# Attention heads of a fused transformer program: a value tile projected behind every fourth product of the maxima, where it was every third

## The chip, the cores and the metric

The program runs on one core of a Trainium2 chip, as one launch. The metric is the device time of the launch in microseconds, here written us.

## What is computed

The input is a sequence of 2048 tokens of width 256, with a second sequence of 1601 tokens (the context) and a condition vector. Four layers follow one another: self-attention, cross-attention and a feed-forward part; cross-attention alone; a layer that gathers evidence from the context and routes among three experts; and again self-attention, cross-attention and a feed-forward part. All is in float32. The five multi-head attentions concern us here; each is, with 16 heads of width 16:

```python
def _attn(q, k, v):
    scale = 1.0 / math.sqrt(HEAD_DIM)
    scores = jnp.einsum('bqhd,bkhd->bhqk', q, k) * scale
    w = jax.nn.softmax(scores, axis=-1)
    out = jnp.einsum('bhqk,bkhd->bqhd', w, v)
    B, Lq = (out.shape[0], out.shape[1])
    return out.reshape(B, Lq, D_MODEL)
```

Two of the five have 2048 keys (self-attention), three have 1601 (cross-attention). The values come from one more projection, `v = source @ W` with or without a bias.

## The kernel before

Every attention is one block of the program (`attention_phase`). Its work is cut into 16 units: a unit is 4 heads (`HG`) by 512 queries. The softmax needs the greatest score of each query before the first exponential. So the scores are made twice: once with queries on the partitions for the maxima (a "product of the maxima", `take_piece`, line 785 for 512 keys and line 789 for the last 65 keys), which VectorE reduces (lines 943 and 946), and a second time with keys on the partitions (`score`, line 811), with the maximum already subtracted by way of two additional rows of the queries. ScalarE takes the exponential (line 908), and the products with the values follow (`weigh`, line 825).

With 2048 keys a unit has 64 products of the maxima and 16 tiles of values (`KT`); with 1601 keys it has 52 products and 13 tiles, so always `PER_UNIT == HG * KT`. Before the first exponential of an attention, TensorE issues `FIRST = PER_UNIT + LEAD` products, 82 or 70: all of unit 0 and `LEAD` = 18 of unit 1. I call this stretch, from the first product to the first `score`, the head of the attention. There are five heads, one after another in the program, each between a projection phase and the long main part of its attention.

Into the head the value tiles are projected as well (`project_v`, line 835: two matrix products in full float32, each of which stands as two records in the trace, so one tile has four). ScalarE copies each tile out of PSUM (line 890), and in the three attentions that have a bias for the values GpSimd adds it (line 968). TensorE executes strictly in the order in which the code issues:

- A product writes one of 4 banks (`mxp`) and waits until product n - 4 has been reduced: `pe.wait_ge(s_mt.sem, s_mt.at(n - 3))`. In the head VectorE reduces products in pairs (`step = HALVES`), (0, 1), (2, 3) and so on, and takes a pair once both are there. So TensorE can be two pairs ahead of the end of a reduction, and no more.
- A value tile goes to one of 3 banks (`scores`) and waits for the copy of the tile three before.
- After product `PER_UNIT + TURN_LEAD` (8 into unit 1) TensorE waits for all tiles to be copied and turns the maxima of unit 0 (line 799). They are written to memory and loaded back as the two rows of the queries.

Of the kernel before, what the change touches and what calls it, by code (L numbers as in the profile page):

```python
# [27 lines left out]
HG = 4  # L28
# [660 lines left out]
def attention_phase(nc, m, nk, masked, values, operands):  # L689
# [9 lines left out]
    KT = -(-nk // P)  # L699
# [18 lines left out]
    with ExitStack() as ctx:  # L718
# [54 lines left out]
        def _(pe):  # L773
            def take_piece(n):

                what, u, i, qt, part, e = stream[n]
                g = u % NG
                rows = slice(HALF_ROWS * e, HALF_ROWS * e + MAX_ROW)
                pe.wait_ge(s_mt.sem, s_mt.at(n - 3))
                if n == u * PER_UNIT:  # L780
                    pe.wait_ge(s_q[u % QRING].sem, s_q[u % QRING].at(16 * LOADS * (u // QRING + 1)))
                    pe.wait_ge(s_k[g // 2].sem, s_k[g // 2].at(16 * LOADS))
                if what == "part":
                    key, width = whole[part]
                    last = pe.matmul(mxp[:, n % 4, 0:width], qst[rows, u % QRING, i, qt * P:(qt + 1) * P],  # L785
                                     kst[rows, g, i, key:key + width], start=True, stop=True)
                else:
                    for t in range(QT):
                        last = pe.matmul(mxp[:, n % 4, t * rest:(t + 1) * rest],  # L789
                                         qst[rows, u % QRING, i, t * P:(t + 1) * P],  # L790
                                         kst[rows, g, i, rest_key:nk], start=True, stop=True)
                last.then_inc(s_mx.sem, 1)

            def turn(u):

                r = turn_turn(u)
                pe.wait_ge(s_m2.sem, s_m2.at(u + 1))
                pe.wait_ge(s_p.sem, s_p.at(r - 2))
                pe.transpose(scores[0:PARTS * items, r % 3, 0:P],
                             mcols[:, u % 2, :, :].rearrange("p a n -> p (a n)").bitcast(F32), m.ident[:, :]  # L800
                             ).then_inc(s_st.sem, 1)
# [29 lines left out]
            def project_v(t):  # L831
                pe.wait_ge(s_tk.sem, s_tk.at(t - 2))
                r = tile_rows(nk, t)
                for k in range(KD):
                    last = pe.matmul(scores[0:r, t % 3, 0:D], v_src[:, k, t * P:t * P + r], vw[:, k, :],  # L835
                                     start=(k == 0), stop=(k == KD - 1))
                last.then_inc(s_pr.sem, 1)
# [3 lines left out]
            t = 0  # L841
            for n in range(FIRST):
                if n == PER_UNIT + TURN_LEAD:
                    pe.wait_ge(s_tk.sem, s_tk.at(KT))
                    turn(0)
                take_piece(n)
                if n % 3 == 2 and t < KT:
                    project_v(t)
                    t += 1
            assert t == KT  # L850
# [3 lines left out]
            n, h = FIRST, 0  # L854
# [1176 lines left out]
```

## Time and profile before

| | |
|---|---|
| median of 3 runs | 4400.55 us (4389.74 to 4403.58) |
| the profiled execution, its own time | 4393.13 us |
| its span, first to last instruction | 4391.3 us |
| TensorE busy | 3958.3 us (90%) |
| VectorE busy | 3388.1 us (77%) |
| ScalarE busy | 2883.5 us (66%) |
| mean granted TensorE clock | 0.955 of full |
| the five heads together | 265.31 us (6.0% of the span) |

The busy shares are averages over stages with different limits, so they say little about a head. A head is read from its own stretch of the timeline: which engine starts late, and after whom.

### The profile page before, as it was taken

The page shows a single profiled execution, that of the slowest core. Times are in us where ns is not written, and L with a number is a line of the kernel's source. Part 1 is how long each engine was busy: PE and PEld are TensorE (multiplying, and loading weights), DVE is VectorE, ACT ScalarE, POOL GpSimd, SP SyncE. Part 2 cuts the span into 40 slices and gives each one's busy share as a digit, 9 for nine tenths or more (in the row PEclk, how much of TensorE's full clock was granted, in tenths as well). Part 3 has the DMA queues.
Part 4 walks back from the last instruction along what each step waited for, and adds up shares of the span by engine and source line. Part 5 has one row for each costly group of instructions (what it writes and reads, how often), then busy time and mean ns, then how long its engine had stood idle before and what let it go on. Part 6 is the DMA issues. An engine that isn't in the chain of part 4 may idle for free. (4 is left out here: it accounts for less than half of the span.)

```text
span 4391.3 us, 73220 instructions
## 1 busy us (share of the span) xinstructions
PE 3958.3 (90%) x28512; PEld 1942.5 (44%) x28512; DVE 3388.1 (77%) x5997; ACT 2883.5 (66%) x5460; POOL 245.6 (6%) x192
## 2 busy tenths in 40 slices
PE   5799999879999897999988999879999987999988
PEld 3333333433333483333346678733333343333347
DVE  5899999479999557999943324469999946999954
ACT  2388888528888633888852323318888861888864
POOL 2000000100000111000010000020000012000012
PEclk8899999979999998999998989979999997999999
DMA  5200000130000003000000010040000004000000
GB/s 176 94 13 13 9 13 9 45 110 13 17 13 13 24 25 112 17 13 14 13 12 30 1 41 1 11 145 9 13 13 12 10 20 136 13 13 16 14 16 29
DMA packets 79367, 143.90 MB, mean 33 GB/s; under 512 B 15629, under 2 KB 33614, under 8 KB 76715
## 3 DMA queue, kind: packets, MB, share of 16 engines
q1 hardware_dynamic: 71144, 119.66, 8.5%
q10 hardware_dynamic: 7878, 19.57, 1.6%
q8 instruction: 225, 3.69, 0.3%
q14 instruction: 120, 0.98, 0.1%
HBM read 94.90 MB, written 44.27 MB: 32 GB/s over the span
## 5 line engine op out<-in xcount | busy, mean ns | idle before, releaser
L943 DVE TENSOR_REDUCE at_mpart<-at_mxp 128x1 f32<-128x512 f32 (+1 forms) x4174 | 2669.1, 705 | 137.4 <-PE at_mxp L785 125.9
L908 ACT ACTIVATE at_probs<-at_scores 128x512 f32<-128x512 f32 (+1 forms) x4377 | 2327.0, 603 | 340.8 <-PE at_scores L811 328.0
L785 PE MATMUL at_mxp<-kst,qst 62*128 62x512 f32 x4352 | 1470.5, 451 | 98.9 <-PEq L474 60.1
L811 PE MATMUL at_scores<-qst,kst 64*128 64x512 f32 (+1 forms) x4377 | 1465.5, 436 | 0.4 <-ACT at_probs L908 0.4
L825 PE MATMUL at_acc<-at_probs,at_vst 128*32 128x256 f32 (+3 forms) x13320 | 1326.3, 470 | 141.6 <-ACT at_probs L908 117.2
L811 PEld LDWEIGHTS at_scores<-qst,kst 64*128 64x128 f32 (+1 forms) x4377 | 687.9, 184 | 970.0 <-ACT at_probs L908 851.4
L785 PEld LDWEIGHTS at_mxp<-kst,qst 62*128 62x128 f32 x4352 | 672.9, 190 | 178.6 <-DVE at_mpart L943 89.7
L825 PEld LDWEIGHTS at_acc<-at_probs,at_vst 128*32 128x32 f32 (+1 forms) x13320 | 264.4, 108 | 723.6 <-ACT at_probs L908 392.9
L1092 DVE RECIPROCAL op_rd<-op_po 128x16 f32<-128x16 f32 x80 | 18.7, 234 | 209.8 <-PE op_po L1045 209.5
L1786 DVE TENSOR_TENSOR ex_hid_low<-ctxT,ex_hid_high 128x512 fp32r<-128x512 f32 x56 | 38.7, 691 | 139.0 <-ACT ex_hid_high L1721 139.0
L890 ACT COPY at_vst<-at_scores 128x256 f32<-128x256 f32 (+1 forms) x71 | 26.5, 373 | 179.2 <-PE at_scores L835 179.2
L388 POOL TENSOR_SCALAR nm_xn<-x_sb,x_mean_var,nm_rstd 128x256 f32<-128x256 f32 x32 | 41.9, 1319 | 1789.2 <-DVE nm_rstd L369 1789.2
L524 PE MATMUL pj_ps<-attn,w 128*128 128x512 f32 x256 | 126.0, 637 | 17.2 <-DVE attn L560 11.9
L1717 ACT ACTIVATE ctxT<-ex_pu,mod 128x512 f32<-128x512 f32 x56 | 38.5, 688 | 139.4 <-PE ex_pu L1680 121.1
L1256 DVE TENSOR_TENSOR ff_hid_low<-ff_hid,ff_hid_high 128x512 fp32r<-128x512 f32 x64 | 47.2, 738 | 102.2 <-ACT ff_hid_high L1243 102.0
L1236 ACT ACTIVATE ff_hid<-ff_pu,mod 128x512 f32<-128x512 f32 x64 | 44.2, 690 | 103.2 <-PE ff_pu L1195 103.2
L1083 ACT COPY op_aT<-op_pt 128x256 f32<-128x256 f32 x80 | 29.8, 373 | 104.3 <-PE op_pt L1053 104.3
L1443 ACT ACTIVATE ev_probs<-ev_ps,ev_nb 128x1601 f32<-128x1601 f32 x16 | 25.5, 1597 | 104.1 <-DVE ev_nb L1413 104.1
L908 ACT ACTIVATE at_probs<-at_mxp 128x512 f32<-128x512 f32 (+1 forms) x167 | 93.5, 763 | 0.0
L1378 PE MATMUL ev_po<-ev_probsT,v_sb 128*128 128x512 f32 (+1 forms) x208 | 92.4, 597 | 0.7 <-ACT ev_probsT L1429 0.7
L789 PE MATMUL at_mxp<-kst,qst 62*128 62x66 f32 x768 | 88.6, 269 | 3.9 <-DVE at_mpart L943 3.8
L1062 PE MATMUL op_py<-op_w,op_aT 128*128 128x256 f32 x320 | 84.5, 390 | 5.7 <-POOL op_bb L1031 5.1
(233 smaller groups left out, 3808.8 us busy)
## 6 DMA issues: line engine op xcount, KB each, us to landing
q_parts<-pj_parts SPq DMA_DIRECT2D x40, 512.0 KB, 3.9
qst<-q_parts SPq DMA_DIRECT2D x300, 64.0 KB
k_parts<-pj_parts SPq DMA_DIRECT2D x34, 512.0 KB, 3.3
qst<-q_parts SPq DMA_DIRECT2D x300, 32.0 KB
kst<-k_parts ACTq DMA_DIRECT2D x12, 400.2 KB
kst<-k_parts SPq DMA_DIRECT2D x12, 400.2 KB
kst<-k_parts ACTq DMA_DIRECT2D x8, 512.0 KB
kst<-k_parts SPq DMA_DIRECT2D x8, 512.0 KB
```

Of the source, the lines that this page charges most:

```text
L388: nc.gpsimd.tensor_scalar(xn[:, t, :], m.x[:, t, :], m.x_mean_var[:, t, 0:1], rstd[:, t:t + 1], ALU.subtract, ALU.mult).then_inc(s_np.sem, 1)
L524: last = pe.matmul(ps[:, i % 4, 0:n], w[k], x[k], start=(k == 0), stop=(k == KD - 1))
L785: last = pe.matmul(mxp[:, n % 4, 0:width], qst[rows, u % QRING, i, qt * P:(qt + 1) * P], kst[rows, g, i, key:key + width], start=True, sto ...
L789: last = pe.matmul(mxp[:, n % 4, t * rest:(t + 1) * rest], qst[rows, u % QRING, i, t * P:(t + 1) * P], kst[rows, g, i, rest_key:nk], start ...
L811: return pe.matmul(score_bank(h)[0:r, :], kst[rows, U % NG, j // 2, s * P:s * P + r], qst[rows, U % QRING, j // 2, :], start=True, stop=True)
L825: last = pe.matmul(acc[32 * j:32 * j + 2 * DH, queries], vst[0:r, s, g * HG + j, :], probs[0:r, G % 2, j, queries], start=(s == 0 and q0 = ...
L908: nc.scalar.activation(probs[0:r, G % 2, order[h], :], score_bank(h)[0:r, :], ACT.Exp, scale=1.0 / DH ** 0.5).then_inc(s_p.sem, 1)
L943: nc.vector.reduce_max(mpart[:, u % 2, e:e + step, i * QT + qt, part], mxp[:, n % 4:n % 4 + step, 0:whole[part][1]], AX).then_inc(s_mt.sem ...
L1062: last = pe.matmul(py[:, t % 2, 0:D], aT[:, t % 2, k, :], w[:, k, :], start=(k == 0), stop=(k == KD - 1))
L1236: nc.scalar.activation(hid[:, i % RG, :], pu[:, i % RU, :], ACT.Gelu, bias=cols(m.mod, b1_col + f)).then_inc(s_g.sem, 1)
L1256: nc.vector.tensor_tensor(hr[1][:, i % RG, :], hid[:, i % RG, :], hr[0][:, i % RG, :].bitcast(F32), ALU.subtract).then_inc(s_hl.sem, 1)
L1378: last = pe.matmul(po[:, k, :], m.v[0:r, kt, k * P:(k + 1) * P], probsT[0:r, c % 2, kt, :], start=(kt == 0), stop=(kt == NC2 - 1))
```

## The change

One condition in the TensorE program changes. A value tile follows a product when `n % 4 == 3`, where it did when `n % 3 == 2`. In a head with 16 tiles the last tile moves from product 47 to product 63, in one with 13 tiles from product 38 to product 51, the last product of unit 0. How many products, tiles and reductions there are stays, and nothing else moves: the order on VectorE, ScalarE, SyncE and GpSimd is the same in both programs.

```diff
@@ -844,7 +844,7 @@
                     pe.wait_ge(s_tk.sem, s_tk.at(KT))
                     turn(0)
                 take_piece(n)
-                if n % 3 == 2 and t < KT:
+                if n % HG == HG - 1 and t < KT:
                     project_v(t)
                     t += 1
             assert t == KT
```

On TensorE, at the end of the first head (L785 is a product of the maxima, L835 a value tile, L799 the turn of the maxima):

```order
 L835 MATMUL at_scores<-v_weights,attn 128x256 x2
-L785 MATMUL at_mxp<-kst,qst 128x512 x3
+L785 MATMUL at_mxp<-kst,qst 128x512 x4
 L835 MATMUL at_scores<-v_weights,attn 128x256 x2
-L785 MATMUL at_mxp<-kst,qst 128x512 x24
+L785 MATMUL at_mxp<-kst,qst 128x512 x8
 L799 MATMUL at_scores<-ident_sb,at_mcols 32x128
 L785 MATMUL at_mxp<-kst,qst 128x512 x10
```

Behind the last value tile 34 products of the head stood alone; now 18 do.

On TensorE, near the start of the second head, which has 1601 keys (L789 is a product of the last 65 keys, four instructions each, so x8 is one pair):

```order
-L785 MATMUL at_mxp<-kst,qst 128x512 x3
+L785 MATMUL at_mxp<-kst,qst 128x512 x4
 L835 MATMUL at_scores<-v_weights,ctxT 128x256 x2
 L789 MATMUL at_mxp<-kst,qst 128x66 x8
-L785 MATMUL at_mxp<-kst,qst 128x512
+L785 MATMUL at_mxp<-kst,qst 128x512 x2
 L835 MATMUL at_scores<-v_weights,ctxT 128x256 x2
```

Before, a value tile stands by turns behind the first and behind the second product of a pair; in the changed program it stands behind a whole pair always, behind every second one.

## Rows read from the trace of the kernel before

**Rows 1.** Page, first lines: busy time, share of the span, instructions.
```profile
PE 3958.3 (90%) x28512; PEld 1942.5 (44%) x28512; DVE 3388.1 (77%) x5997; ACT 2883.5 (66%) x5460; POOL 245.6 (6%) x192
```
**Rows 2.** Windows, one per head, each from its first product to its first score.
```profile
core 0: us, PE busy (x) PEld busy (x) DVE busy (x) ACT busy (x) POOL busy (x), PEclk, DMA share, GB/s
134.68:190.74 56.06, 45.04 (x147) 22.16 (x148) 46.03 (x43) 6.22 (x17) 3.32 (x1) 0.80 0.29 71
914.01:966.47 52.46, 45.27 (x141) 23.68 (x142) 37.82 (x37) 5.10 (x14) 3.32 (x1) 0.66 0.24 63
1678.03:1727.44 49.41, 41.24 (x142) 21.46 (x142) 37.73 (x37) 5.10 (x14) 12.79 (x14) 0.74 0.25 67
2903.75:2963.52 59.77, 49.66 (x148) 24.73 (x148) 46.27 (x43) 6.22 (x17) 14.99 (x17) 0.73 0.27 67
3681.29:3728.90 47.61, 39.02 (x141) 20.16 (x142) 37.54 (x37) 5.10 (x14) 12.68 (x14) 0.79 0.27 69
sum 265.31, PE 220.22 PEld 112.20 DVE 205.40 ACT 27.73 POOL 47.12; mean PE 44.04 PEld 22.44 DVE 41.08 ACT 5.55 POOL 9.42
```
**Rows 3.** Timeline of TensorE, first head: start, us, engine, line, count, idle before.
```profile
145.61 0.49 PE L785 MATMUL at_mxp<-kst,qst 62*128 62x512 f32 x1 [0.63 <-DVE at_mpart L943]
146.03 1.13 PE L835 MATMUL at_scores<-v_weights,attn 128*128 128x256 f32 x4
147.10 0.72 PE L785 MATMUL at_mxp<-kst,qst 62*128 62x512 f32 x3
147.74 1.13 PE L835 MATMUL at_scores<-v_weights,attn 128*128 128x256 f32 x4
148.97 0.50 PE L785 MATMUL at_mxp<-kst,qst 62*128 62x512 f32 x2
150.10 0.50 PE L785 MATMUL at_mxp<-kst,qst 62*128 62x512 f32 x1 [0.63 <-DVE at_mpart L943]
```
**Rows 4.** Timeline of VectorE, first head.
```profile
143.20 3.49 DVE L943 TENSOR_REDUCE at_mpart<-at_mxp 128x2 f32<-128x1024 f32 x3 [0.97 <-PE at_mxp L785]
147.69 3.49 DVE L943 TENSOR_REDUCE at_mpart<-at_mxp 128x2 f32<-128x1024 f32 x3 [1.00 <-PE at_mxp L785]
...
170.18 12.54 DVE L943 TENSOR_REDUCE at_mpart<-at_mxp 128x2 f32<-128x1024 f32 x11 [1.01 <-PE at_mxp L785]
```
**Rows 5.** Timeline of TensorE, second head, first stretch.
```profile
917.14 1.22 PE L785 MATMUL at_mxp<-kst,qst 62*128 62x512 f32 x3
918.29 2.07 PE L835 MATMUL at_scores<-v_weights,ctxT 128*128 128x256 f32 x4
920.29 1.22 PE L785 MATMUL at_mxp<-kst,qst 62*128 62x512 f32 x3
```
**Rows 6.** Windows of 2.5 us where the clock rises, heads 1 to 5.
```profile
137.50:140.00 2.50, 2.50 (x7) 1.43 (x7) 1.30 (x2) 0.38 (x1) 0.50 (x1) 0.56 1.01 213
932.50:935.00 2.50, 2.50 (x7) 1.18 (x6) 1.67 (x2) 0.37 (x1) 0.00 (x0) 0.50 0.00 0
935.00:937.50 2.50, 2.50 (x11) 1.35 (x9) 1.60 (x2) 0.37 (x1) 0.00 (x0) 1.00 0.00 0
1687.50:1690.00 2.50, 2.50 (x8) 1.42 (x7) 1.65 (x2) 0.37 (x1) 0.73 (x1) 0.63 0.52 181
2920.50:2923.00 2.50, 2.30 (x8) 1.33 (x7) 2.50 (x3) 0.37 (x1) 0.62 (x2) 0.79 0.50 175
3686.00:3688.50 2.50, 2.17 (x9) 1.14 (x9) 2.50 (x3) 0.37 (x1) 0.73 (x1) 0.97 1.10 238
```
**Rows 7.** Timeline of TensorE, first head, behind the last value tile.
```profile
173.73 0.72 PE L785 MATMUL at_mxp<-kst,qst 62*128 62x512 f32 x2 [0.62 <-DVE at_mpart L943]
174.86 0.79 PE L785 MATMUL at_mxp<-kst,qst 62*128 62x512 f32 x2 [0.41 <-DVE at_mpart L943]
```
**Rows 8.** Timeline of ScalarE and GpSimd: early exponentials; a bias in the third head.
```profile
198.11 1.58 ACT L908 ACTIVATE at_probs<-at_scores 128x512 f32<-128x512 f32 x3 [1.77 <-PE at_scores L811]
...
1708.03 0.73 POOL L968 TENSOR_TENSOR at_vst<-at_vst,v_bias 128x256 f32<-128x256 f32 x1 [0.98 <-ACT at_vst L890]
```

## The prediction

> **What bounds the kernel now.** I read the page first: TensorE is busy for 90% of the span and VectorE for 77% [rows 1], but the edit touches only five short stretches, so the page alone can't price it. The windows over the five heads come second [rows 2]: they take 265.31 us together, of which VectorE works 205.40 and TensorE shows 220.22. Neither is full, so in a head the two wait for each other. Nothing can hide a head: the first exponential needs the maxima of a whole unit, and TensorE issues the scores behind all the products in its own order. What a head gets shorter, the program gets shorter.
>
> The timeline of the first head shows the wait. From 147.10 on TensorE issues three products, a value tile, two products, and then waits 0.63 us for a reduction, issues one product and the next tile [rows 3]. VectorE runs three pairs in a row, 3.49 us, then stands idle 1.00 us for a product, every time [rows 4]. The period is 147.69 - 143.20 = 4.49 us for six products and two tiles. The reason is where every other tile stands: in the middle of a pair. TensorE is let go at 150.10 by the reduction that frees two banks, issues the first product of a pair into one of them, and must then do a tile (1.07 us, from 146.03 to 147.10 one period earlier) before that pair's second product. VectorE needs both products, and has at that moment only one pair, 1.13 us of work, left.
>
> Behind the last tile VectorE is never idle: 11 pairs in 12.54 us, spaced by one pair per issue of TensorE, 174.86 - 173.73 = 1.13 us [rows 4, 7]. So 1.13 us per pair, 0.565 per product, is the floor of a head, and the tiles raise a head above it.
>
> The clock makes two regimes. The second head runs 21.0 us at a granted clock of 0.50, the 1.2 GHz level, and then goes to 1.00, which is 2.4 GHz [rows 6]. At half clock the period of three products and a tile is 920.29 - 917.14 = 3.15 us, with no idle time on TensorE: three products take 918.29 - 917.14 = 1.15 us and the tile 2.00 [rows 5]. One more product is 512 columns at 1.2 GHz, 0.43 us, a little over a third of the 1.15. Here TensorE is the bound.
>
> How long each head is cold follows from the window in which the clock rises: with a share of 0.56 in 137.50 to 140.00 it rose 0.30 us before the end, and likewise for the others [rows 6]. That gives 139.70 - 134.68 = 5.0 us, 935.00 - 914.01 = 21.0, 1689.35 - 1678.03 = 11.3, 2921.55 - 2903.75 = 17.8 and 3686.15 - 3681.29 = 4.9, together C = 60 us.
>
> **The change part by part.** Nothing is removed or added: 71 tiles (16, 13, 13, 16, 13), 382 products (two heads of 82, three of 70), all reductions, copies and DMAs stay. What changes is which products the tiles lie beside.
>
> *Before, priced by the model.* A warm tile with its three products costs 4.49/2 = 2.25; a cold one 3.15; products behind the last tile 0.565 each, 34 in two heads and 31 in three, 161 in all. In the cold 60 us lie 60/3.15 = 19.0 tiles. Sum: 60 + (71 - 19.0) x 2.25 + 161 x 0.565 = 60 + 116.9 + 91.0 = 267.9 us, against the 265.3 measured [rows 2]. The model is 1% high, so differences of it can be used.
>
> *After, warm.* A tile now stands behind two whole pairs, A and B. Follow one path from the start of B's reduction: the reduction 1.13; to the release of the next product 0.15 (pair C of [rows 4] ends at 147.69 + 2 x 1.13 = 149.95, the product starts at 150.10 [rows 3]); the two products 0.43 and 0.21 up to the tile (145.61 to 146.03, and 147.10 to 147.74 for three); the tile 1.07; then the two products of A, 0.21 for the first and 0.59 from the start of the second to VectorE's start (147.10 to 147.69 [rows 3, 4]); A's reduction 1.13, behind which B's starts. That is 1.13 + 0.15 + 0.64 + 1.07 + 0.80 + 1.13 = 4.92 us, and it spans two periods, because TensorE may run two pairs ahead. So 2.46 us per four products and a tile, where VectorE's floor is 4 x 0.565 = 2.26. The trace of before has no such pattern, so I bound it: from below by the floor 2.26, from above by the case in which a tile costs over the floor what it costs now, 2.25 - 1.70 = 0.55, hence 2.81. I take 2.46, since each of its terms is a row.
>
> *After, cold.* One product more at full occupation of TensorE: 3.15 + 0.43 = 3.58. VectorE needs only 2.26 in that time, so TensorE stays the bound.
>
> *After, behind the last tile.* 18 products in each head, 90 in all: 90 x 0.565 = 50.9. The turn at product 8 of unit 1 comes four pairs behind the last tile, 4.5 us, and the tile's copy takes 0.37 of that; the bias takes 0.73 us per tile [rows 8] against 2.46 between tiles, and must be ready only by the first score, nine pairs or 10 us later. These cost nothing, as long as that distance of 10 us stands. The queries of unit 1 are wanted earlier now, about 41 us into the first head where it was 46; the DMA share of the window at 932.50, 18 us into the second head, is already 0.00 [rows 6], so they too are free.
>
> *Sum with the same 60 us cold.* 60/3.58 = 16.8 tiles are cold, so 60 + (71 - 16.8) x 2.46 + 50.9 = 60 + 133.4 + 50.9 = 244.3 us. Against 267.9 that is **23.6 us less**: about 5.5 per head with 16 tiles, 4.2 with 13. With 2.26 in place of 2.46 it would be 34 less, with 2.81 it would be 5 more.
>
> From the profiled execution's 4393.1 this gives 4369.5; from the median of the runs, 7.4 us above it, 4377.0. The profiled one lies within the spread of the three, so I take the middle: **4373 us**. 0.3% of the time, 13 us, is about what a measurement of this kernel can tell from no change.
>
> **The rivals.**
>
> *Warm stalls as now, or longer cold stretches: within 0.3%.* The cold stretches differ from 4.9 to 21.0 us though TensorE does the same in each from its first product on, and I can't derive their length. In the model a cold microsecond costs 1 - 2.46/3.58 = 0.31 us. If C grew from 60 to 93 us, 10 us more of the saving would be gone and 13 left; the same happens if a tile's warm period came out at 2.64. For it: a tile is a smaller share of a cold period after (2.00 of 3.58, before of 3.15). Against: TensorE is without a gap in both, and the rise came in all five heads. Result some 4385 to 4400.
>
> *The clock stays at half through the heads: slower.* Behind the last tile two products, which took 0.50 us [rows 3], take 0.72 at 173.73 and 0.79 from 174.86 on [rows 7]: the clock has fallen. The first head's mean clock of 0.80 [rows 2] means 22.4 us at half, which is the 5.0 of its start and all the 17.4 up to the first score, though TensorE's gap there is only 0.41 us per pair. If four products between tiles were enough to keep it down, a head would be bound by TensorE at 3.58: 71 x 3.58 + 50.9 = 305.1 us, 37 us more than 267.9, some 4434. It decides at C = 135 us, beyond which the change loses. Against it: warm, the new order leaves TensorE fewer gaps, not more. Its work per period is 6 x 0.21 + 2 x 1.07 = 3.4 of 4.49 us now (76%) and 8 x 0.21 + 2.14 = 3.8 of 4.92 after (78%).
> A sentence of the Trainium skill stands on each side of this. "TensorE: Matmul & The Clock Gate", in its section on a second failure mode, psum-queue depth-cycling, says that short idles between groups of matmuls that cycle through PSUM banks can make the clock fall and rise again; by that rule this rival would come true in the warm part. The trace so far shows gaps of 0.63 us every 4.49 us with the clock at 1.00 throughout, so it does not agree here. The same page, in Part 1, says that sustained activity releases the throttle; the second head, busy without a gap for 21.0 us at 0.50, shows that this can take far longer than in the first.
>
> *Given back behind the head.* The first scores run at half clock too, and ScalarE waits 1.77 us there at 198.11 [rows 8]. If the rise came one such wait later in each head, 9 us go and 15 stay: still faster, 4382.
>
> *More than forecast.* If VectorE never waits when warm (2.26), or the cold stretches shrink to 5 us each (35 x 0.31 = 11 us), 34 us are saved: 4362.
>
> **How the numbers follow.** The forecast with its neighbours that are faster by over 13 us: 0.80 (the sum itself 0.60, given back 0.08, more than forecast 0.12). Within 13 us: 0.13. Slower by over 13: 0.07, of which the clock rival 0.05. The range leaves out the slower rival and the outermost of both ends: 4356 (34 us off the profiled execution is 4359, and a little of run to run) to 4392 (half of the within case).
>
> **What would show it.** In the trace after: a warm period in which VectorE reduces two or four pairs in a row with an idle time of 0.2 to 0.5 us once in four pairs, where it was 1.00 in three; TensorE's period 4.92 for eight products; heads of about 50.5, 48.5, 45, 54.5 and 43 us; nine pairs without a gap behind the last tile; and the main parts as long as before. I am wrong if VectorE idles behind every tile for over 0.5 us, or if the clock rises later than 21 us into the heads.

## The result, and the profile after

The changed kernel takes 4346.49 us (median of 4 runs, 4344.96 to 4350.14), the kernel before 4395.18 (median of 4). The ratio is 0.9889, with a 95% interval of 0.9868 to 0.991. It is faster by 49 us or 1.1%, about twice the 23.6 us that I forecast, and 10 us below the low end of my range.

The windows over the five heads of the changed kernel, each from its first product of the maxima to its first score:

```profile
core 0: us, PE busy (x) PEld busy (x) DVE busy (x) ACT busy (x) POOL busy (x), PEclk, DMA share, GB/s
132.09:179.52 47.43, 39.22 (x147) 20.04 (x148) 45.50 (x43) 6.21 (x17) 3.32 (x1) 0.90 0.33 84
905.89:946.11 40.22, 33.63 (x141) 18.09 (x142) 37.29 (x37) 5.09 (x14) 3.32 (x1) 0.88 0.31 83
1657.40:1697.81 40.41, 33.53 (x142) 17.96 (x142) 37.28 (x37) 5.09 (x14) 12.80 (x14) 0.88 0.31 82
2875.78:2924.44 48.66, 40.98 (x148) 20.88 (x148) 45.58 (x43) 6.21 (x17) 15.00 (x17) 0.85 0.32 82
3643.41:3683.65 40.24, 33.66 (x142) 18.09 (x142) 37.30 (x37) 5.09 (x14) 12.70 (x14) 0.88 0.31 82
sum 216.96, PE 181.02 PEld 95.06 DVE 202.94 ACT 27.69 POOL 47.15; mean PE 36.20 PEld 19.01 DVE 40.59 ACT 5.54 POOL 9.43
```

Against [rows 2] the heads have gone from 265.31 to 216.96 us, 48.4 less. That is all of the gain. VectorE works as long as before (202.94 against 205.40), TensorE shows 39 us less, and the mean clock in a head, which was 0.66 to 0.80, is 0.85 to 0.90. The rest of the span is 4391.3 - 265.31 = 4126.0 before and 4346.2 - 216.96 = 4129.2 after, so nothing was won there.

TensorE at the start of the first head of the changed kernel, to be held against [rows 3] and [rows 5]:

```profile
132.09 1.22 PE L785 MATMUL at_mxp<-kst,qst 62*128 62x512 f32 x4 [11.01 <-PEq L474]
133.24 2.07 PE L835 MATMUL at_scores<-v_weights,attn 128*128 128x256 f32 x4
135.25 1.06 PE L785 MATMUL at_mxp<-kst,qst 62*128 62x512 f32 x4
136.23 1.13 PE L835 MATMUL at_scores<-v_weights,attn 128*128 128x256 f32 x4
...
140.86 0.50 PE L785 MATMUL at_mxp<-kst,qst 62*128 62x512 f32 x2 [0.27 <-DVE at_mpart L943]
141.29 1.13 PE L835 MATMUL at_scores<-v_weights,attn 128*128 128x256 f32 x4
142.35 0.49 PE L785 MATMUL at_mxp<-kst,qst 62*128 62x512 f32 x2
143.14 0.50 PE L785 MATMUL at_mxp<-kst,qst 62*128 62x512 f32 x2 [0.30 <-DVE at_mpart L943]
```

Three things are to be seen. Four cold products and a tile take 135.25 - 132.09 = 3.16 us, as long as three and a tile did. A warm pair takes 0.50 us, and the tile starts 0.43 behind the pair's start (140.86 to 141.29), practically as behind a single product (146.03 - 145.61 = 0.42 in [rows 3]). And the warm period is 143.14 - 140.86 = 2.28 us (2.27 over the whole head), the floor of two reductions of 1.13 us.

VectorE in the same head, which answers to [rows 4]:

```profile
133.03 2.36 DVE L943 TENSOR_REDUCE at_mpart<-at_mxp 128x2 f32<-128x1024 f32 x2 [5.97 <-PE at_mxp L785]
136.18 35.32 DVE L943 TENSOR_REDUCE at_mpart<-at_mxp 128x2 f32<-128x1024 f32 x31 [0.80 <-PE at_mxp L785]
```

It runs 31 pairs on end; the 1.00 us gap behind every third pair is gone.

The windows of 2.5 us in which the clock rises in that head:

```profile
132.09:134.59 2.50, 2.50 (x7) 1.67 (x8) 1.56 (x2) 0.00 (x0) 2.50 (x1) 0.50 0.51 134
134.59:137.09 2.50, 2.50 (x10) 1.18 (x9) 1.70 (x2) 0.37 (x1) 0.82 (x1) 0.72 1.14 246
137.09:139.59 2.50, 1.77 (x9) 0.88 (x8) 2.50 (x4) 0.37 (x1) 0.00 (x0) 1.00 1.02 216
```

I measured the cold start of each head in windows of 1 us: 3.9, 4.9, 4.3, 7.9 and 4.9 us, 25.9 together, where [rows 6] gave 60.

### The profile page after: what moved, and what is told of

Read it like the earlier page. It is cut to its first block and busy times, and to the rows that moved or that the text cites. A ratio compares the mean times of both kernels' runs of the same rounds, so it can differ in the third digit from the quotient of the medians.

```text
span 4346.2 us, 73220 instructions
## 1 busy us (share of the span) xinstructions
PE 3919.5 (90%) x28512; PEld 1924.4 (44%) x28512; DVE 3385.7 (78%) x5997; ACT 2882.8 (66%) x5460; POOL 245.4 (6%) x192
## 5 line engine op out<-in xcount | busy, mean ns | idle before, releaser
L785 PE MATMUL at_mxp<-kst,qst 62*128 62x512 f32 x4352 | 1445.2, 445 | 89.2 <-PEq L474 59.2
L785 PEld LDWEIGHTS at_mxp<-kst,qst 62*128 62x128 f32 x4352 | 663.3, 188 | 158.1 <-issue 80.6
L1786 DVE TENSOR_TENSOR ex_hid_low<-ctxT,ex_hid_high 128x512 fp32r<-128x512 f32 x56 | 38.7, 691 | 138.9 <-ACT ex_hid_high L1721 138.9
L620 ACT CAST pj_parts<-attn 128x512 fp32r<-128x512 f32 (+1 forms) x48 | 28.1, 587 | 92.3 <-DMA q_parts<-pj_parts 34.9
```

## The experiments

All kernels ran beside runs of the kernel before, whose medians lay between 4389.9 and 4395.2 us; each ratio is against the runs beside it. Heads are the sum over five. Cold start is the sum over the five heads of the stretch at half clock that a head begins with, or that begins within 2 us of its first product. Both come from one profile each.

| kernel | time, us | ratio to before (95%) | heads, us | cold start, us |
|---|---|---|---|---|
| before | 4395.18 | 1 | 265.3 | 60.0 |
| before, once more | 4398.82 (1 run) | | 268.2 | 68.0 |
| the change | 4346.49 | 0.9889 (0.9868 to 0.991) | 217.0 | 25.9 |
| the change, once more | 4342.36 (1 run) | | 216.4 | 22.7 |
| whole_pairs | 4354.68 | 0.9912 (0.9894 to 0.993) | 224.3 | 20.9 |
| every4_split | 4525.38 | 1.0292 (1.0265 to 1.0318) | 391.7 | nearly all |
| same_half | 4381.47 | 0.9975 (0.9961 to 0.9989) | 247.6 | 73.8 |
| every2 | 4378.42 | 0.9959 (0.9944 to 0.9974) | 248.5 | 30.3 |
| every4_first | 4352.38 | 0.9899 (0.9884 to 0.9914) | 220.0 | 23.4 |
| before_warm | 4384.37 | 0.9975 (0.9965 to 0.9986) | 259.9 | 44.0 |
| after_warm | 4339.49 | 0.9874 (0.9858 to 0.989) | 211.7 | 6.8 |
| after_warm_tail | 4340.75 | 0.9891 (0.9874 to 0.9908) | 213.0 | 3.4 |

The theories: (1) what costs is a tile inside a pair; (2) its rival, the number of products between tiles is what counts; (3) the two products of a pair run side by side on the two halves of TensorE's rows. Beside them stood the clock.

**Whole pairs at the old density.** Against the change:

```diff
-                if n % HG == HG - 1 and t < KT:
+                if n % 6 in (1, 5) and t < KT:
```

> Tiles behind products 1, 5, 7, 11 and so on: two tiles per six products as in the kernel before, but none of them inside a pair. Theory 1 (what costs is the tile inside a pair, which holds VectorE up while one half of the pair lies ready): VectorE's 1.0 us gap every third pair goes, the warm period of six products and two tiles falls from 4.49 to 3.4 to 3.5 us, heads 225 to 240 us together, 27 to 42 us less than before. Theory 2 (what counts is how many products lie between two tiles, three or four): the density is that of the kernel before, so the period stays near 4.5 us, heads near 265 us, the time within 5 us of before.

The heads took 224.3 us, just below the 225 to 240 that theory 1 gave and far from the 265 of theory 2. VectorE in the first head of this kernel:

```profile
139.42 6.91 DVE L943 TENSOR_REDUCE at_mpart<-at_mxp 128x2 f32<-128x1024 f32 x6 [0.26 <-PE at_mxp L785]
146.59 6.92 DVE L943 TENSOR_REDUCE at_mpart<-at_mxp 128x2 f32<-128x1024 f32 x6 [0.25 <-PE at_mxp L785]
```

Six pairs (12 products, four tiles) take 7.17 us, or 3.59 per six products against 4.49, a little over my 3.4 to 3.5. Of the change's 48 us of heads, 41 come without a change of density, by moving every other tile out of the middle of a pair. Not all of the 41 is VectorE's gap: the cold starts shrank too, from 60.0 to 20.9 us, which at 0.28 us of head per cold us (worked out under same_half) is 11 us, an estimate.

**The new density, every pair split.**

```diff
-                if n % HG == HG - 1 and t < KT:
+                if n % HG == HG - 2 and t < KT:
```

> Tiles behind products 2, 6, 10 and so on: one per four products as in the change, but each inside a pair. Theory 1: every second reduction waits for release 0.15, product 0.43, tile 1.07 and product 0.59, so a warm period of 1.13 + 2.24 = 3.37 us in place of 2.27, a VectorE gap of 1.1 us at every tile, heads 280 to 300 us together, 20 us or so slower than before and 65 to 75 us slower than the change. Theory 2: the density is that of the change, heads near 217 us, the time that of the change, some 48 us below before.

This has the change's density and is 2.9% slower than before, so theory 2 falls. The loss is larger than theory 1 gave: 391.7 us of heads, where it had 280 to 300. TensorE in the third head of this kernel, the only one that got warm:

```profile
1737.59 0.50 PE L785 MATMUL at_mxp<-kst,qst 62*128 62x512 f32 x1 [1.14 <-DVE at_mpart L943]
1738.02 1.13 PE L835 MATMUL at_scores<-v_weights,ctxnT 128*128 128x256 f32 x4
1739.08 0.73 PE L785 MATMUL at_mxp<-kst,qst 62*128 62x512 f32 x3
1740.96 0.49 PE L785 MATMUL at_mxp<-kst,qst 62*128 62x512 f32 x1 [1.15 <-DVE at_mpart L943]
...
1749.23 0.79 PE L785 MATMUL at_mxp<-kst,qst 62*128 62x512 f32 x1 [0.96 <-DVE at_mpart L943]
1749.95 2.07 PE L835 MATMUL at_scores<-v_weights,ctxnT 128*128 128x256 f32 x4
1751.96 1.22 PE L785 MATMUL at_mxp<-kst,qst 62*128 62x512 f32 x3
1754.14 0.79 PE L785 MATMUL at_mxp<-kst,qst 62*128 62x512 f32 x1 [0.96 <-DVE at_mpart L943]
```

The warm period is 1740.96 - 1737.59 = 3.37 us, to the hundredth what theory 1 gave. But the clock falls again about 7 us after it rose, and the cold period is 1754.14 - 1749.23 = 4.91. The other four heads never left half clock (mean clock 0.50). A split pair thus costs twice here: by its wait, and by the clock. Unlike the cold starts of before, these cold stretches have waits of TensorE in them, 0.96 us in each 4.91, so this run can't tell whether the order or the waits keep the clock down.

**Both products of a pair on one half of the rows.** Inside the heads the blocks of keys and the halves change places in the order of the products, and VectorE's output follows:

```diff
-                out += [("part", u, i, qt, k, e) for k in range(len(whole)) for e in range(HALVES)]
+                group = [("part", u, i, qt, k, e) for k in range(len(whole)) for e in range(HALVES)]
+                if len(out) + len(group) <= HG * -(-nk // P) + LEAD:
+                    two = len(whole) // 2 * 2
+                    group = [("part", u, i, qt, k + dk, e) for k in range(0, two, 2) for e in range(HALVES)
+                             for dk in range(2)] + group[two * HALVES:]
+                out += group
...
+                if what == "part" and step > 1 and stream[n + 1][5] == e:
+                    nc.vector.reduce_max(mpart[:, u % 2, e, i * QT + qt, part:part + 2],
+                                         mxp[:, n % 4:n % 4 + 2, 0:whole[part][1]], AX).then_inc(s_mt.sem, step)
```

> The change, with the order of the products inside the heads so altered that both of a pair use the same half of TensorE's rows (two blocks of keys for one head), where they use different halves now; with 1601 keys two pairs of three are altered. Theory 3 (the two products of a pair run side by side because they use different rows, which is why four products and a tile take 3.16 us cold and not 3.58): cold period 3.58, two products at 0.72 and not 0.50 us warm, warm path 4.95 us per two periods or 2.48 us per tile, heads 229 to 237 us together, 12 to 20 us slower than the change. Its rival (a product behind another is cheap for a reason that has nothing to do with rows, as the start-up counted once): cold 3.16, warm 2.27, heads 217, the time of the change.

TensorE in the first head of this kernel:

```profile
144.22 0.73 PE L790 MATMUL at_mxp<-kst,qst 62*128 62x512 f32 x2
145.20 0.73 PE L790 MATMUL at_mxp<-kst,qst 62*128 62x512 f32 x2 [0.26 <-DVE at_mpart L948]
145.86 1.13 PE L840 MATMUL at_scores<-v_weights,attn 128*128 128x256 f32 x4
...
149.19 0.73 PE L790 MATMUL at_mxp<-kst,qst 62*128 62x512 f32 x2
150.17 0.73 PE L790 MATMUL at_mxp<-kst,qst 62*128 62x512 f32 x2 [0.26 <-DVE at_mpart L948]
```

and VectorE:

```profile
142.79 4.62 DVE L948 TENSOR_REDUCE at_mpart<-at_mxp 128x2 f32<-128x1024 f32 x4 [0.35 <-PE at_mxp L790]
147.76 4.62 DVE L948 TENSOR_REDUCE at_mpart<-at_mxp 128x2 f32<-128x1024 f32 x4 [0.35 <-PE at_mxp L790]
```

A pair takes 0.73 us in place of 0.50, and two tiles take 150.17 - 145.20 = 4.97 us (4.95 expected) with a gap of 0.35 us every four pairs. So theory 3 holds, and its rival (2.27 us per tile) falls: the work, the density and the whole pairs are those of the change, and a pair takes 0.23 us more when both products want the same rows. The Trainium skill states this in "TensorE: Matmul & The Clock Gate", Part 3 on packing small matmuls by row and column tiling: products that lie in different tiles of the array run at the same time. The trace agrees, with 0.50 us for a pair on two halves and 0.73 on one. The heads are 11 us above my upper bound, and here too it is the clock: the cold starts add up to 73.8 us, not 26, which at 1 - 2.27/3.16 = 0.28 us per us is 13 us more, an estimate. Cold, my period of 3.58 was not right either: the first four products took 1.15 us up to the tile, the next four 1.73. What decides between the two stays open.

**The other whole pair, and every whole pair.**

```diff
-                if n % HG == HG - 1 and t < KT:
+                if n % HG == 1 and t < KT:
```

> A tile behind products 1, 5, 9 and so on: one per four products, behind the other whole pair. Theory 1 says it is the change over again: warm period 2.27 us, VectorE without a gap, heads 215 to 221 us, the time within 6 us of the change, and a cold start of 4 to 8 us per head if whole pairs are what lets the clock rise early.

220.0 us of heads, cold starts of 4.0 to 6.3 us, and 32 pairs on end on VectorE in the first head: the change over again, as theory 1 has it. With `n % HALVES == 1` a tile stands behind every pair:

> A tile behind every whole pair. No pair is split, so theory 1 alone would have it as fast as the change; but a pair and a tile keep TensorE 0.43 + 1.07 = 1.50 us, above the 1.13 us of a reduction, so TensorE is the bound while tiles last: with 20 us cold, 20 + (71 - 7.3) x 1.49 + 240 x 0.565 = 250 us of heads, 15 us less than before and 33 us more than the change. If the spacing had no part, heads would be 217.

248.5 us of heads. VectorE in the first of them:

```profile
140.21 1.23 DVE L943 TENSOR_REDUCE at_mpart<-at_mxp 128x2 f32<-128x1024 f32 x1 [0.26 <-PE at_mxp L785]
141.71 1.23 DVE L943 TENSOR_REDUCE at_mpart<-at_mxp 128x2 f32<-128x1024 f32 x1 [0.28 <-PE at_mxp L785]
```

The spacing does matter on this side: a pair and a tile keep TensorE 141.71 - 140.21 = 1.50 us, and VectorE waits 0.26 to 0.28 us at each. Every second pair is the densest spacing tried at which VectorE never waits.

**TensorE kept busy before the heads.** The same addition to both kernels, into a bank (`idle`) that nobody reads:

```diff
             if rope:
                 rotate(NF - 1)
+            if stored:
+                m.heads = getattr(m, "heads", 0) + 1
+                for _ in range((11, 10, 13, 14, 11)[m.heads - 1]):
+                    pe.matmul(idle[:, :], m.ident[:, :], feature_jobs[-1][1][0], start=True, stop=True)
```

> The kernel before, with 10 to 14 idle products (float32, 512 columns, never read) at the end of TensorE's part of each projection phase, so that it isn't idle before a head. If the cold start of a head is what the idle time before it leaves, the heads start at full clock and C goes from 60 to 70 us to under 10. The heads are then 71 x 2.25 + 91.0 = 251 us or a little less in place of 265, the time 12 to 19 us below before. That is the clock's whole share in before; what the change gains over this kernel is then due to the order alone: 71 x 2.25 + 91.0 - 71 x 2.27 - 50.9 = 38.7 us. If on the other hand the order of before itself can't hold or raise the clock, C stays in the tens of us.

> The change with the same idle products. C goes from 26 us to under 10, heads 71 x 2.27 + 50.9 = 212 us or a little less where they were 217, the time 5 to 8 us below the change and 37 to 40 us below before_warm.

The change came out as expected: four heads start and stay at full clock up to the last tile, 211.7 us against 212. The old order did not: four of its five heads had 3.4 to 20.5 us at half clock, 44.0 together. Windows of the third head of before_warm, at its start and when the clock came back:

```profile
1669.59:1672.09 2.50, 2.50 (x7) 1.44 (x7) 1.23 (x1) 0.00 (x0) 2.50 (x1) 0.57 0.52 141
1672.09:1674.59 2.50, 2.50 (x6) 1.34 (x6) 1.26 (x2) 0.37 (x1) 1.55 (x2) 0.50 1.09 238
...
1687.09:1689.59 2.50, 2.50 (x7) 1.20 (x6) 1.67 (x3) 0.37 (x1) 0.41 (x1) 0.50 0.00 0
1689.59:1692.09 2.50, 2.50 (x9) 1.50 (x9) 1.55 (x2) 0.37 (x1) 0.72 (x2) 0.84 0.00 0
```

It entered at full clock, lost it within the first window and stayed at half for 20.5 us, busy without a gap. The order didn't cause the fall itself. It came 0.3 us into the head, before the two orders differ, and the third head of after_warm fell there too:

```profile
1651.35:1653.85 2.50, 2.50 (x7) 1.67 (x8) 1.57 (x2) 0.00 (x0) 2.50 (x1) 0.51 0.55 154
1656.35:1658.85 2.50, 2.50 (x9) 1.36 (x8) 1.76 (x3) 0.37 (x1) 0.63 (x1) 0.63 1.01 218
```

Both had stood idle just before, for 2.13 and 2.32 us, since the idle products didn't reach up to the head. What differs is the time to get the clock back: 20.5 us with the old order, 6.8 with the new. So the idle time before a head is not the whole cause of a cold start, and once the clock is down, the old order again took longer in this profile. The order may have a part in the fall as well: the first head stood idle for 1.55 us before its first product in both kernels, and only the old order lost the clock there, 1.0 us in. The gain of before_warm is 10 us, less than the 12 to 19 expected, and after_warm is 45 us below before_warm, more than the 38.7.

**The clock held up to the scores.**

```diff
                     project_v(t)
                     t += 1
+                elif n >= PER_UNIT and n % HALVES == 1:
+                    pe.matmul(acc[:, 0:D], m.ident[:, :], vw[:, 0, :], start=True, stop=True)
```

> The change with the idle products before each head, and one more idle product (float32, 256 columns, into a bank that is overwritten before it is read) behind each pair of the 18 products after the last tile. TensorE's work there is 0.43 + 0.43 us per 1.13 us of a reduction, so the heads keep their 212 us. If the first scores are slow because the clock has fallen in that stretch, it now stays at 1.00 up to them, ScalarE's wait of 1.95 us behind the first seven exponentials falls below 0.5, and the program takes 5 to 12 us less than with the idle products before the heads alone, near 4330. If the exponentials are late for another reason, the time stays near 4339.

A miss. The clock was 1.00 up to and behind the first scores, but ScalarE's wait in the first head fell only from 1.95 to 1.60 us. In that head the clock fell a little later, near 183:

```profile
183.00:185.50 2.50, 2.50 (x12) 0.81 (x14) 1.08 (x2) 0.91 (x2) 0.00 (x0) 0.52 0.03 7
```

But that stretch is short. Windows of 40 us around the first score, from 10 us before it to 30 behind it, in the first and the fourth head, first of after_warm and then of after_warm_tail:

```profile
168.02:208.02 40.00, 35.15 (x232) 13.10 (x230) 37.96 (x57) 24.78 (x47) 0.00 (x0) 0.83 0.01 2
2905.35:2945.35 40.00, 35.03 (x232) 13.04 (x230) 37.91 (x57) 24.73 (x47) 0.73 (x1) 0.83 0.01 2
...
168.51:208.51 40.00, 37.87 (x251) 15.00 (x251) 38.27 (x58) 25.25 (x48) 0.00 (x0) 0.96 0.01 2
2905.39:2945.39 40.00, 37.67 (x261) 14.89 (x263) 39.40 (x60) 26.51 (x50) 0.73 (x1) 1.00 0.01 2
```

Over the five heads such windows hold 61 us at half clock in after_warm and 7 in after_warm_tail. So the cold stretch around the first scores was all but removed, and the time is still that of after_warm within the intervals: the heads are 1.3 us longer, the rest of the span is 1.7 us shorter. Half clock there costs next to nothing, as the second branch of the expectation has it. What makes the early exponentials late isn't shown.

**Both kernels once more.**

> The kernel before, unchanged, profiled once more, to see whether the stretches at half clock at the start of the heads (5.0, 21.0, 11.3, 17.8 and 4.9 us, 60 us in all) are the same in another execution. If their length hangs on the order of the products alone, they come out again at 60 us or close to it and the heads at 265 us. If it is chance, as I forecast when I kept 60 us for both kernels, the sum moves by tens of us and the heads by 0.29 us for each of them.

> The changed kernel, unchanged, profiled once more. If its order is what makes the clock rise early, the cold starts of the heads are again 4 to 8 us each, 20 to 35 us in all, and the heads 214 to 220 us together. If the 26 us were luck, they come out anywhere between that and the 60 to 68 us of the kernel before, and the heads up to 229 us.

Cold starts of before: 5.0, 21.0, 11.3, 17.8, 4.9 and 10.1, 17.8, 11.2, 17.8, 11.1 us. Of the change: 3.9, 4.9, 4.3, 7.9, 4.9 and 4.2, 4.0, 6.5, 4.0, 4.0. The length varies from one execution to the next, but the order moves its scale: 60 and 68 us per launch against 26 and 23. The other kernels with whole pairs on both halves stand with the change: whole_pairs 4.0 to 4.6 us, every4_first 4.0 to 6.3, every2 4.2 to 10.1.

## Why the prediction was wrong, point by point

- **What bounds a head**, that the two engines wait for each other over a tile inside a pair, and that what a head saves the program saves: right. The whole gain is in the five heads, and every4_split and whole_pairs show the cause.
- **Before, priced by the model**, 267.9 us, and **behind the last tile**, 0.565 us per product: right within 1%, without a term for the copies, biases and loads.
- **After, warm**, the term of 4.92/2 = 2.46 us per tile: this is the first step that failed. I counted the pair's second product as 0.21 us of its own, once before the tile and once behind it. It runs beside the first: the tile starts 0.43 us behind the pair's start, not 0.64. The rows that I cited had the sign: in [rows 3] two products last 0.50 us where one lasts 0.49, and the 0.64 up to the tile is for three products, where my rule would give 0.43 + 2 x 0.21 = 0.85. Without the two times 0.21 the path is 4.50 us, shorter than two floors, VectorE is the bound, and the period is 2.27, practically the lower bound that I had named. On the 54 warm tiles of my sum that is 54.2 x 0.19 = 10 us. In same_half, where the second product does cost its own time, the period is 4.97/2 = 2.48 us, close to the 2.46 that I had.
- **After, cold**, 3.15 + 0.43 = 3.58: the same mistake. It measured 3.16, since the fourth product fills the place beside the third. With C still 60, 19.0 tiles are cold and not 16.8, which is 2.2 x 2.27 = 5 us.
- **Sum with the same 60 us cold**: the third. I held the cold starts fixed in the sum, though I couldn't derive them; that they might shrink to 5 us each stood only in "more than forecast". They did shrink, to 25.9 us in all, and 34.1 x 0.28 is 10 us. The repeats gave 68.0 us for before and 22.7 for the change, so this belongs to the change and is no luck of one run, though the length of a single cold start varies.
- Together 10 + 5 + 10 = 25 us, which with the 23.6 makes 48.5 us against 48.4 measured in the heads. The model then gives 219.4 for them, measured 217.0, with the same excess as for before.
- **The rivals.** The slower one (the clock stays at half) took the right quantity with the wrong sign for this order; every4_split is where it happened. "More than forecast", at 4362, named both causes, but as alternatives and not together. "Given back behind the head" did not come: the rest of the span is 3.2 us longer than before in the first two profiles and 4.6 us shorter in the repeats. My argument from TensorE's gaps said little on the clock: a cold head of before has none.
- **The start**: I set out from 4397, and the later medians of before were 4390 to 4395, which is 2 us or more of the miss.

What stays open is what in the order sets the length of a cold start. In the 25 heads with whole pairs on both halves (the change twice, whole_pairs, every4_first, every2) it was over 8 us once. In the 20 heads with products standing alone or with both of a pair on one half (before twice, every4_split, same_half) it was over 8 us 16 times, and 3.8 to 5.0 us in the other four. So the difference is one of frequency, and the mechanism isn't shown.

## What to carry to other kernels

When an order is cut by a filler, look at what the consumer takes as one piece and put the filler between pieces; the density matters only once the producer is full. Before adding up instructions on TensorE, check whether neighbours use different rows: then two of them cost as one, and a lone one costs as much as two. And don't hold the clock's cold stretches fixed when the order of TensorE changes, nor price every one of them alike: by my estimate a cold us cost 0.28 us in the heads, and around the first scores it cost next to nothing.

## What I had not expected of the hardware

- Two products of 62 rows each on different halves took 0.50 us together at full clock, one alone 0.49 to 0.50, and two on the same half 0.73.
- The same stream of instructions, busy without a gap, got full clock after 4.9 us in one head and 21.0 in another of one launch; with whole pairs on both halves it took 3.9 to 10.1 us in 25 heads, and over 8 in one of them only.
- A head that was entered at full clock could lose it at once and need some 20 us to get it back (third head of before_warm, behind 2.13 us of idle time).
- Taking away all but 7 of the 61 us at half clock around the first scores left the time as it was (4339.49 and 4340.75 us).
